# Dot-product attention over field pairs: the first tile in four field blocks, the last tile's softmax in two parts, and unread products between the first transposes

## The chip, the cores and the metric

The kernel runs on one core of one Trainium2 chip. The metric is the time of one execution on the device, in microseconds. A core has five engines that run side by side: PE (TensorE, matmuls and transposes, with PEld its weight loads), DVE (VectorE), ACT (ScalarE), POOL (GpSimd, which here issues the gathers) and SP (SyncE, which here issues the other DMAs). They synchronise by semaphores. The matmul results go to PSUM, eight banks of 512 fp32 values on each of 128 partitions.

## What is computed

```python
# BATCH 512 rows, 33 tables (fields), 128 wide
e = stack([tbl_f[ids[:, f]] for f in range(33)], axis=1)      # [512, 33, 128]
row, col = np.triu_indices(33, k=1)                            # 528 pairs
inner = e[:, row] * e[:, col]
fm = relu(einsum('bpd,ad->bpa', inner, attn_W) + attn_b)
scores = einsum('ba,bpa->bp', gnn, fm)
attn = softmax(scores, axis=1)
attn_output = einsum('bp,bpd->bd', attn, inner) * 100.0
h = concatenate([gnn, attn_output, gnn], axis=1)
y = relu(relu(h @ W_top1 + b_top1) @ W_top2 + b_top2) @ W_top3
```

## The kernel before

**Tiles and steps.** The 512 rows are four tiles of 128. A tile has 32 steps ("quads", `n` counts all 128 steps, `k` is the step within its tile) of four rows with all 528 pairs each, so 2112 columns. The pairs of a row are written as 16 shifts of a ring of 33 fields: the product of shift s and field i is field i times field i+s+1, and the row in `emb` is 49 wide, since its first 16 fields stand there again behind the 33.

**One step.** DVE forms the products into `prod` (L294), ACT copies 1416 of the 2112 columns rounded into `high` (L467), DVE puts the rest of those into `low` (L313). PE multiplies the other 696 columns by `wT` directly (L580, two matmuls, each two passes), and the 1416 as three banks of 472 by three matmuls each (L595, "split"). ACT applies the relu (L473, L481, L485) into `fm_x` and `fm_y`. After every second step PE runs the scores of two steps (L617): each of the four rows of a step goes to its own group of 32 partitions, with a 32-column window of `diag` as weights, so a row's scores accumulate in one partition of the banks `SCX` and `SCY` over the whole tile.

**Order.** Each engine runs a hand-written sequence. In a step PE does `direct(n+1)`, perhaps four transposes of the next tile's gathered fields (L561, steps `X_SLOTS`) or a y multiply of the tile before (L628, steps `Y_SLOTS`), then `split(n)` and after even steps `score(n // 2 - 1)`. DVE does `product(n+2)`, perhaps parts of the softmax of the tile before (maximum in step 2, scale in step 4: L344 to L360), then `low_part(n+1)` and perhaps the y products (L325); the y sum (L333) comes a step later. ACT does `high_part(n+1)`, `relu_x(n+1)`, perhaps a copy of transposed fields to `emb` (L424), then `relu_y(n)`.

**Softmax and y.** The scaled weights are written into `square` as a matrix per row, stored to DRAM by SP (L203), and come back four rows at a time as block-diagonal matrices `ymat`, with the gathered rows in `yrows` (L219, L222). A y event handles 16 rows: PE multiplies (L628), DVE multiplies by the lower fields and sums (L325, L333) into `zT`. The last tile has no next tile to hide this in: its softmax follows the last score, and after the MLP of the other 384 rows (L658, L668, L676) PE runs its 32 stacks (L704), DVE four products and four sums (L399, L407), and then come the last 128 rows' layers.

**Start.** POOL gathers the first tile's 33 fields one after another (L265). PE transposes them in groups of four as they land, ACT copies each group to `emb` and repeats the first 16. DVE forms the products of the first two steps in two pieces, 12 and 21 of 33 columns wide, the second when all fields are there.

## Time and profile before

| | |
|---|---|
| median of three runs | 655.96 us (655.63 to 656.03) |
| the profiled execution, its own time | 655.3 us |
| its span, first to last instruction | 653.5 us |
| mean granted TensorE clock | 0.997 |
| PE busy | 606.0 us (93%) |
| DVE busy | 556.2 us (85%) |
| ACT busy | 515.4 us (79%) |
| POOL busy | 209.1 us (32%) |
| first products on PE | 48.96 us |
| last score products | 619.02 us |

The span is what the profile covers, and the execution's own time is 1.8 us longer. Busy time says how long an engine had an instruction under way; the chain that ended last says which of them set the end. Matmuls overlap, so the mean duration of one is longer than the distance to the next. The granted clock has two levels here, 1.2 and 2.4 GHz, and 1.0 is the higher.

### The profile page before, as it was taken

Reading aid. Unit: us, or ns where it says so; the run is one execution under the profiler, and the core shown is the slowest. Engines: PE = TensorE matmul, PEld = TensorE weight load, DVE = VectorE, ACT = ScalarE, POOL = GpSimd, SP = SyncE. Lnnn points to the kernel's source line nnn. Section 1 sums busy time; section 2 is a strip of 40 time slices with the busy share of each in tenths; the row PEclk is TensorE's granted clock in tenths of the full one; section 3 lists DMA queues with packets and bytes.
Section 4 is the critical chain, followed back from the end, with each engine's and each line's share of the span. In section 5 each row is a group of like instructions: output and inputs, shape, how many; then the busy total and the mean of one; then the engine's idle time right before and its main releaser. Section 6 shows DMA issues by size and latency. Waiting matters only on the chain.

```text
span 653.5 us, 10699 instructions
## 1 busy us (share of the span) xinstructions
PE 606.0 (93%) x4177; PEld 426.2 (65%) x4177; DVE 556.2 (85%) x340; ACT 515.4 (79%) x614; POOL 209.1 (32%) x143
## 2 busy tenths in 40 slices
PE   2229999999999999999999999999999999999995
PEld 1116676666666677677766777676766777677665
DVE  2028999899999999999999999999999999999525
ACT  2327899998889989998789989988789788878631
POOL 6765888488882667650000000000000000000200
PEclk9999999999999999999999999999999999999998
DMA  2123111311114221214000110001002800010020
GB/s 62 53 74 118 37 30 33 145 27 32 33 33 170 67 70 44 55 49 150 0 1 36 41 42 22 20 21 22 2 1 68 236 21 21 21 42 2 1 65 1
DMA packets 40467, 32.10 MB, mean 49 GB/s; under 512 B 22433, under 2 KB 35873, under 8 KB 39906
## 3 DMA queue, kind: packets, MB, share of 16 engines
q1 hardware_dynamic: 35618, 14.37, 8.7%
q0 software_dynamic: 4800, 17.05, 8.2%
q8 instruction: 34, 0.56, 0.4%
q14 instruction: 15, 0.12, 0.1%
HBM read 20.85 MB, written 10.55 MB: 48 GB/s over the span
## 4 chain that ended last, share of the span: by engine, by line
PE 91%; POOL 4%; issue 2%; DVE 1%; DMA 1%; ACT 1%; DVEq 0%
PE pp L595 38%; PE pp L580 26%; PE pp L617 19%; POOL rows L265 4%; PE pp L628 3%; PE pp L561 2%; PE pp L658 1%; PE pp L668 1%; DVE prod L399 1%; PE pp L704 1%; DVE zT L407 1%; DMA rows<-in_tbl_dram,ids_sb 0%; DMA ids_sb<-in_ids_dram 0%; PE pp L676 0%; DVE prod L294 0%
## 5 line engine op out<-in xcount | busy, mean ns | idle before, releaser
L294 DVE TENSOR_TENSOR prod<-emb 128x2112 f32<-128x2112 f32 (+2 forms) x130 | 302.0, 2324 | 48.3 <-ACT emb L424 37.6
L265 POOL DMA_INDIRECT rows<-in_tbl_dram,ids_sb x132 | 202.5, 1534 | 79.8 <-issue 36.6
L313 DVE TENSOR_TENSOR low<-prod,high 128x1416 fp32r<-128x1416 f32 x128 | 208.5, 1629 | 18.5 <-ACT high L467 17.6
L580 PE MATMUL pp<-prod,wT 128*128 128x348 f32 x512 | 181.2, 476 | 3.2 <-DVE prod L294 2.2
L467 ACT ACTIVATE high<-prod 128x1416 fp32r<-128x1416 f32 x128 | 179.5, 1403 | 1.7 <-DVE prod L294 1.7
L595 PE MATMUL pp<-high,w_hi 128*128 128x472 f32 x384 | 170.6, 444 | 0.0
L481 ACT ACTIVATE fm_y<-pp,attn_b_sb 128x944 f32<-128x944 f32 x128 | 134.1, 1048 | 41.6 <-PE pp L595 41.6
L595 PE MATMUL pp<-high,w_lo 128*128 128x472 f32 x384 | 144.8, 377 | 0.0
L595 PE MATMUL pp<-low,w_hi 128*128 128x472 f32 x384 | 144.8, 377 | 0.0
L580 PEld LDWEIGHTS pp<-prod,wT 128*128 128x128 f32 x512 | 92.4, 191 | 71.1 <-issue 41.5
L473 ACT ACTIVATE fm_x<-pp,attn_b_sb 128x696 f32<-128x696 f32 x128 | 107.9, 843 | 34.6 <-PE pp L580 34.4
L274 POOL MEMSET emb<- 128x4096 f32 x1 | 3.5, 3522 | 316.4 <-DVE zT L333 316.4
L617 PE MATMUL pp<-fm_y,diag 128*32 128x354 f32 x1024 | 99.7, 460 | 0.0
L485 ACT ACTIVATE fm_y<-pp,attn_b_sb 128x472 f32<-128x472 f32 x128 | 84.6, 661 | 0.0
L595 PEld LDWEIGHTS pp<-high,w_hi 128*128 128x128 f32 x384 | 72.5, 189 | 16.2 <-issue 1.3
L595 PEld LDWEIGHTS pp<-high,w_lo 128*128 128x128 f32 x384 | 72.7, 189 | 15.3 <-issue 0.2
L595 PEld LDWEIGHTS pp<-low,w_hi 128*128 128x128 f32 x384 | 72.3, 188 | 10.6
L617 PE MATMUL pp<-fm_x,diag 128*32 128x174 f32 x1024 | 62.8, 317 | 1.1 <-ACT fm_y L485 1.1
L424 ACT ACTIVATE emb<-pp 128x512 f32<-128x512 f32 (+1 forms) x36 | 37.0, 1029 | 28.0 <-PE pp L561 28.0
L617 PEld LDWEIGHTS pp<-fm_x,diag 128*32 128x32 f32 x1024 | 26.7, 108 | 43.7 <-issue 43.4
L561 PE MATMUL pp<-ident,rows 128*128 128x128 f32 x132 | 24.6, 313 | 30.9 <-DMA rows<-in_tbl_dram,ids_sb 30.9
L561 PEld LDWEIGHTS pp<-ident,rows 128*128 128x128 f32 x132 | 18.2, 159 | 41.3 <-DMA rows<-in_tbl_dram,ids_sb 34.5
(53 smaller groups left out, 223.8 us busy)
## 6 DMA issues: line engine op xcount, KB each, us to landing
rows_scratch<-rows POOLq DMA_DIRECT2D x4, 2048.0 KB, 6.6
yrows<-rows_scratch SPq DMA_DIRECT2D x24, 256.0 KB
rows<-in_tbl_dram,ids_sb POOLq DMA_INDIRECT x132, 3.1
square_scratch<-square SPq DMA_DIRECT2D x4, 528.0 KB, 2.7
ymat<-square_scratch SPq DMA_DIRECT2D x96, 16.0 KB
rows<-in_W_top_dram SPq DMA_DIRECT2D x1, 768.0 KB, 4.6
rows<-in_W_top_dram SPq DMA_DIRECT2D x1, 512.0 KB, 5.7
emb<-square_scratch SPq DMA_DIRECT2D x4, 128.0 KB, 3.8
```

The source lines that it names most:

```text
L265: pool.indirect_dma_start(out=rows[:, f, :], out_offset=None, in_=tables[f], in_offset=bass.IndirectOffsetOnAxis(ap=ids_sb[:, t, f:f + 1], ...
L294: return nc.vector.tensor_tensor(o, a, b, ALU.mult)
L313: nc.vector.tensor_tensor(low[:, s, :].rearrange("p (c g i) -> p c g i", c=YBANKS, g=QUAD), src, high[:, s, :].rearrange("p (c g i) -> p c ...
L424: nc.scalar.activation(dst, src, ACT.Copy).then_inc(s_copied, 1)
L467: nc.scalar.activation(high[:, s, :].rearrange("p (c g i) -> p c g i", c=YBANKS, g=QUAD), src, ACT.Copy).then_inc(s_high, 1)
L473: nc.scalar.activation(fm_x[:, n % 4, :].rearrange("p (c m) -> p c m", c=XBANKS), pp[:, 0:XBANKS, 0:QUAD * XB], ACT.Relu, bias=attn_b_sb[: ...
L481: nc.scalar.activation(fm_y[:, n % 3, 0:first].rearrange("p (c m) -> p c m", c=YBANKS - 1), pp[:, XBANKS:AUX - 1, 0:QUAD * YB], ACT.Relu, ...
L485: nc.scalar.activation(fm_y[:, n % 3, first:YCOLS], pp[:, AUX - 1, 0:QUAD * YB], ACT.Relu, bias=attn_b_sb[:, 0:1]).then_inc(s_reluy, 1)
L561: last = nc.tensor.transpose(pp[:, bank, c * TILE:(c + 1) * TILE], rows[:, XFIELDS * j + c, :], ident[:, :])
L580: last = nc.tensor.matmul(pp[:, c, 0:QUAD * XB].rearrange("p (g i) -> p g i", g=QUAD), wT[:, :], rhs, start=True, stop=True)
L595: last = nc.tensor.matmul(pp[:, XBANKS + c, 0:cols], w[:, :], p[:, s, c * cols:(c + 1) * cols], start=(a == 0), stop=(a == 2))
L617: last = nc.tensor.matmul(pp[32 * g:32 * g + 32, bank, 0:pairs].rearrange("p (c i) -> p c i", c=banks), diag[n // STRIP % 2][:, at:at + 32 ...
```

## The change

1. *Tile 0 in four blocks of fields.* Its 128 rows are gone through four times, in eight steps each of 16 rows. The first eight steps take the 136 pairs among fields 0 to 16, the next eight the 128 pairs of fields 0 to 15 with 17 to 24, the next those with 25 to 32, and the last eight the 136 pairs among fields 16 to 32. A step has 2176 or 2048 columns. The gathers come in nine groups (`GROUPS0`); the first product waits for five of them, that is 17 fields. The other four groups are transposed and copied in steps 2, 3, 5 and 7 (`P_SLOTS`). The next tile's transposes in tile 0 begin in step 10 instead of 6.
2. *Scores.* A score matmul now covers 264 columns in tiles 1 to 3, and 136 or 128 in tile 0, where each step has 16 of them instead of 8. Row 4k+g (no longer 32g+k) stands in partition 32g+k; the store of the square puts the rows in order. `score` waits for the relus of each of its two steps by itself. `fm_x` and `fm_y` are one buffer `fm` of four slots. In tile 0 `diag` is made for every two steps.
3. *Tile 0's softmax* is scaled into two small rings and two blocks, folded and copied to `square0`.
4. *The last tile's softmax in two parts.* After step 20 the scores so far (80 rows) are taken out, and softmax, store and loads follow in the loop; five y events come in steps 27 to 31. Tile 2's y events move to the even steps 8 to 22, and the weight sum (`W1_SLOT`) from step 28 to 25. After the last score the softmax is done again, and its tail is 12 stacks in three parts of 16 rows instead of 32 stacks in four of 32.
5. *Unread products.* Between the first transposes PE multiplies `ident` by `gT` into a bank that nobody reads, twice after the third group and once each after the fourth and fifth (`keep_busy`).

The diff, cut to its core:

```diff
+RING = FIELDS // 2 + 1
+HALVES = RING // 2
+SIDE = RING - 1
+WHOLE = Shape(QUAD, PAIRS, 87, 118)
+RINGED = Shape(4 * QUAD, RING * HALVES, 23, 30)
+CROSSED = Shape(4 * QUAD, SIDE * HALVES, 22, 28)
...
+GROUPS0 = ((0, 4), (4, 4), (8, 4), (12, 4), (16, 1), (17, 4), (21, 4), (25, 4), (29, 4))
+BEFORE = 5
+P_SLOTS = (2, 3, 5, 7)
...
+CUT = 20
-W1_SLOT = 28
+W1_SLOT = 25
...
+            def products(n):
+
+                sh, e, row, at = shape(n), emb[n // QUADS % 3], row_of(n), 0
+                if n >= QUADS:
+                    w, dims_a, dims_b, first = WIDE, [[0, SHIFTS], [1, FIELDS]], [[1, SHIFTS], [1, FIELDS]], 1
+                elif sh is RINGED:
+                    w, dims_a, dims_b, first = WIDE0, [[0, HALVES], [1, RING]], [[1, HALVES], [1, RING]], 1
+                    at = 0 if n < PHASE else BLOCK
+                else:
+                    w, dims_a, dims_b, first = WIDE0, [[1, SIDE], [0, HALVES]], [[0, SIDE], [1, HALVES]], \
+                        BLOCK + 1 + HALVES * (n // PHASE - 1)
...
+                if n == 0:
+                    dve.wait_ge(s_copied, 1 + BEFORE)
+                    dve.wait_ge(s_emb, REPEATS // 2)
+                elif n == PHASE:
+                    dve.wait_ge(s_copied, PRO - 2)
+                elif n == 2 * PHASE:
+                    dve.wait_ge(s_copied, PRO)
...
+            def keep_busy(n):
+
+                pe.wait_ge(s_split_w, 2)
+                for _ in range(n):
+                    nc.tensor.matmul(pp[:, 0, :], ident[:, :], gT[:, :], start=True, stop=True)
+
+            for g in range(BEFORE):
+                if g >= 2:
+                    pe.wait_ge(s_copied, g)
+                first_transposes(g, XBANKS + g % 2)
+                if g >= 2:
+                    keep_busy(2 if g == 2 else 1)
...
+            store_square(TILES - 1)
+            for j in range(CUT_EVENTS):
+                y_loads(TILES - 1, j)
+            sp.wait_ge(s_y, YEVENTS * (TILES - 1) + CUT_EVENTS)
+            store_square(TILES)
...
-            for g in range(0, TSTACKS, TGROUP):
-                bank, step = (AUX - 1, SCX)[g // TGROUP % 2], g // TGROUP
...
+            for j in range(TPARTS):
+                for c in range(YSTACKS):
```

On PE at the program's start (gT x ident is the unread product). Before:

```order
L561 MATMUL pp<-ident,rows 128x128 x33
L580 MATMUL pp<-prod,wT 128x348 x4
L595 MATMUL pp<-high,w_hi 128x472
```

And now, with what each waits for:

```order
L731 MATMUL pp<-ident,rows 128x128 [waits s_first2,s_copied]
L731 MATMUL pp<-ident,rows 128x128 x3
L738 MATMUL pp<-gT,ident 128x512 [waits s_split_w]
L738 MATMUL pp<-gT,ident 128x512
L731 MATMUL pp<-ident,rows 128x128 [waits s_first3,s_copied]
L731 MATMUL pp<-ident,rows 128x128 x3
L738 MATMUL pp<-gT,ident 128x512 [waits s_split_w]
L731 MATMUL pp<-ident,rows 128x128 [waits s_first4,s_copied]
L738 MATMUL pp<-gT,ident 128x512 [waits s_split_w]
L757 MATMUL pp<-prod,wT 128x368 [waits s_prod,s_copied,s_split_w]
```

Seventeen transposes stand ahead of the first direct product instead of 33, with four unread products among them; one of these stands between the fourth group's transposes and the fifth's.

On DVE around the softmax of tile 0, in step 4 of tile 1. Before:

```order
L294 TENSOR_TENSOR prod<-emb 128x2112
L352 RECIPROCAL inv_total<-total 128x1
L357 TENSOR_SCALAR square<-expd,inv_total 128x16x33
L360 TENSOR_TENSOR square<-square 128x16x16
L313 TENSOR_TENSOR low<-prod,high 128x1416
```

And now:

```order
L386 TENSOR_TENSOR prod<-emb 128x2112 [waits s_low,s_xmm]
L460 RECIPROCAL inv_total<-total 128x1 [waits s_exp]
L455 TENSOR_SCALAR gnn_sb<-expd,inv_total 128x8x17 [waits s_inv]
L455 TENSOR_SCALAR zT<-expd,inv_total 128x8x17
L455 TENSOR_SCALAR ytmp<-expd,inv_total 128x16x8 x2
L487 TENSOR_TENSOR gnn_sb<-gnn_sb 128x8x8 [waits s_fold0]
L487 TENSOR_TENSOR zT<-zT 128x8x8
L490 COPY ytmp<-gnn_sb 128x16x16 [waits s_fold0]
L490 COPY ytmp<-zT 128x16x16
L412 TENSOR_TENSOR low<-prod,high 128x1416 [waits s_ymm,s_high]
```

Nine operations stand between a product and the low part behind it where there were three.

On DVE from step 28 of the last tile to the end. Before (L399 and L407 are the tail's products and sums):

```order
L387 TENSOR_TENSOR rows<-rows 128x512 [waits s_mlpload]
L294 TENSOR_TENSOR prod<-emb 128x2112 [waits s_low,s_xmm]
L313 TENSOR_TENSOR low<-prod,high 128x1416 [waits s_ymm,s_high]
L325 TENSOR_TENSOR ytmp<-emb,pp 128x512 [waits s_z,s_y]
L333 TENSOR_REDUCE zT<-ytmp 128x16 [waits s_ymul]
L313 TENSOR_TENSOR low<-prod,high 128x1416 [waits s_ymm,s_high]
L344 TENSOR_REDUCE neg_max<-scores 128x1 [waits s_sc_out]
```

And now:

```order
L386 TENSOR_TENSOR prod<-emb 128x2112 [waits s_low,s_xmm]
L437 TENSOR_REDUCE zT<-ytmp 128x16 [waits s_ymul]
L412 TENSOR_TENSOR low<-prod,high 128x1416 [waits s_ymm,s_high]
L429 TENSOR_TENSOR ytmp<-emb,pp 128x512 [waits s_z,s_y]
L437 TENSOR_REDUCE zT<-ytmp 128x16 [waits s_ymul]
L412 TENSOR_TENSOR low<-prod,high 128x1416 [waits s_ymm,s_high]
L429 TENSOR_TENSOR ytmp<-emb,pp 128x512 [waits s_z,s_y]
L437 TENSOR_REDUCE zT<-ytmp 128x16 [waits s_ymul]
L429 TENSOR_TENSOR ytmp<-emb,pp 128x512 [waits s_z,s_y]
L437 TENSOR_REDUCE zT<-ytmp 128x16 [waits s_ymul]
L448 TENSOR_REDUCE neg_max<-scores 128x1 [waits s_sc_out]
```

Every one of the last steps now has a y product (L429) and a y sum (L437) of the last tile's own rows.

## Rows read from the trace of the kernel before

**Rows 1.** The page: busy time by engine; the chain that ended last, by engine.

```profile
PE 606.0 (93%) x4177; PEld 426.2 (65%) x4177; DVE 556.2 (85%) x340; ACT 515.4 (79%) x614; POOL 209.1 (32%) x143
...
PE 91%; POOL 4%; issue 2%; DVE 1%; DMA 1%; ACT 1%; DVEq 0%
```

**Rows 2.** Timeline of the start: start, us, engine, line, operation, out and in, count, idle before.

```profile
23.39 0.94 POOL L265 DMA_INDIRECT rows<-in_tbl_dram,ids_sb  x1 [0.30 <-issue]
...
24.74 1.12 PE L561 MATMUL pp<-ident,rows 128*128 128x128 f32 x4 [3.84 <-DMA rows<-in_tbl_dram,ids_sb]
...
48.96 2.66 PE L580 MATMUL pp<-prod,wT 128*128 128x348 f32 x4 [2.17 <-DVE prod L294]
```

**Rows 3.** Chain that ended last, tile 0: start, us, what. L617 is the score.

```profile
64.01 1.92 PE pp L617 x30
...
72.36 1.92 PE pp L617 x32
...
81.12 1.92 PE pp L617 x32
...
201.05 1.92 PE pp L617 x32
```

**Rows 4.** Chain that ended last, pieces of two steps of the last tile.

```profile
516.73 1.38 PE pp L580 x4
518.11 0.89 PE pp L628 x8
...
520.96 1.18 PE pp L580 x4
522.14 1.94 PE pp L595 x9
```

**Rows 5.** Groups by line, shapes apart: count, busy us, mean ns of one, idle before.

```profile
L294 DVE TENSOR_TENSOR prod<-emb 128x2112 f32<-128x2112 f32 x126 | 297.1, 2358 | 10.7
L313 DVE TENSOR_TENSOR low<-prod,high 128x1416 fp32r<-128x1416 f32 x128 | 208.5, 1629 | 18.5 <-ACT high L467 17.6
L265 POOL DMA_INDIRECT rows<-in_tbl_dram,ids_sb x132 | 202.5, 1534 | 79.8 <-issue 36.6 <-PE pp L561 26.7 <-DMA rows_scratch<-rows 12.6
...
L424 ACT ACTIVATE emb<-pp 128x512 f32<-128x512 f32 x32 | 35.4, 1107 | 28.0 <-PE pp L561 28.0
...
L333 DVE TENSOR_REDUCE zT<-ytmp 128x16 f32<-128x512 f32 x24 | 16.3, 680 | 0.0
...
L360 DVE TENSOR_TENSOR square<-square 128x256 f32<-128x256 f32 x4 | 2.6, 641 | 0.1
```

**Rows 6.** Timeline of DVE in step 4 of tile 1.

```profile
212.03 2.36 DVE L294 TENSOR_TENSOR prod<-emb 128x2112 f32<-128x2112 f32 x1
```

**Rows 7.** Chain that ended last, step 5 of tile 1: the split.

```profile
212.69 1.50 PE pp L595 x7
```

**Rows 8.** Chain that ended last, from the last score on.

```profile
618.23 0.66 ACT fm_y L485
...
619.02 1.99 PE pp L617 x32
621.01 5.36 PE pp L658 x16
...
646.14 1.96 PE pp L658 x8
```

**Rows 9.** Timeline of the end: score products and the last stacks, on PE.

```profile
619.02 0.50 PE L617 MATMUL pp<-fm_x,diag 128*32 128x174 f32 x8 [1.12 <-ACT fm_y L485]
...
619.31 0.80 PE L617 MATMUL pp<-fm_y,diag 128*32 128x354 f32 x8
...
633.92 7.31 PE L704 MATMUL pp<-emb 128*128 128x128 f32 x64
```

**Rows 10.** Busy time, granted clock (PEclk) and DMA of one stretch near the end.

```profile
646.20:649.80 3.60, 3.60 (x18) 3.60 (x19) 0.00 (x0) 1.47 (x4) 0.00 (x0) 0.53 0.00 0
```

**Rows 11.** The page: stores of the softmax square, size and us to landing.

```profile
square_scratch<-square SPq DMA_DIRECT2D x4, 528.0 KB, 2.7
```

More of the change, by code:

```diff
@@ L19, with __init__ @@
 BANK = 512
-XBANKS, XB = 2, 87
-YBANKS, YB = 3, 118
-XPAIRS = XBANKS * XB
-YPAIRS = YBANKS * YB
-XCOLS = QUAD * XPAIRS
-YCOLS = QUAD * YPAIRS
+XBANKS, YBANKS = 2, 3
+class Shape:
+    def __init__(self, rows, pairs, xb, yb):
+        assert pairs == XBANKS * xb + YBANKS * yb
+        self.rows, self.pairs, self.xb, self.yb = rows, pairs, xb, yb
+        self.xcols, self.ycols = rows * xb, rows * yb
+RING = FIELDS // 2 + 1
[4 more added lines that the diff above has]
+CROSSED = Shape(4 * QUAD, SIDE * HALVES, 22, 28)
+BLOCK = RING + HALVES
+WIDE0 = 2 * BLOCK
+PHASE = TILE // RINGED.rows
+SLOT_COLS = max(s.rows * s.pairs for s in (WHOLE, RINGED, CROSSED))
+SPLIT_COLS = YBANKS * max(s.ycols for s in (WHOLE, RINGED, CROSSED))
 AHEAD = 2
@@ L125, in field_attention_tower @@
         s_zero = sem("s_zero")
+        s_first = [sem(f"s_first{i}") for i in range(len(GROUPS0))]
         s_field = [sem(f"s_field{i}") for i in range(XEVENTS)]
@@ L362, in _ @@
-            early = XFIELDS * (XEVENTS - 2) - SHIFTS
-            dve.wait_ge(s_copied, PRO - 2)
-            for n in range(AHEAD):
-                products(n, 0, early)
-            dve.wait_ge(s_copied, PRO)
-            dve.wait_ge(s_emb, REPEATS)
-            for n in range(AHEAD):
-                products(n, early, FIELDS - early).then_inc(s_prod, 1)
+                if u > 0:
+                    dve.wait_ge(s_square_out, 16 * u)
+                    nc.vector.memset(wrapped, 0.0).then_inc(s_clear, 1)
@@ L370, in _ @@
+            for n in range(AHEAD):
+                product(n)
             low_part(0)
@@ L609, in score @@
                 for n in (2 * m, 2 * m + 1):
-                    first, end = n % QUADS == 0, n % QUADS == QUADS - 1
-                    for bank, fm, pairs, banks, b in ((SCX, fm_x, XPAIRS, XBANKS, XB), (SCY, fm_y, YPAIRS, YBANKS, YB)):
-                        slots = 4 if bank == SCX else 3
-                        for g in range(QUAD):
-                            at = 32 + 32 * (QUAD * (n % STRIP) + g) - n % QUADS
-                            rhs = AP(tensor=fm, offset=(n % slots) * QUAD * pairs + g * b,
-                                     ap=[[slots * QUAD * pairs, 128], [QUAD * b, banks], [1, b]])
-                            last = nc.tensor.matmul(
-                                pp[32 * g:32 * g + 32, bank, 0:pairs].rearrange("p (c i) -> p c i", c=banks),
-                                diag[n // STRIP % 2][:, at:at + 32], rhs,
-                                start=first, stop=end)
+                    pe.wait_ge(s_relux, n + 1)
@@ new lines, in score @@
+                    pe.wait_ge(s_reluy, n + 1)
+                    sh, phase, width = shape(n), PHASE if n < QUADS else QUADS, min(shape(n).pairs, PAIRS // 2)
+                    for r in range(0, sh.rows, QUAD):
+                        first = r == 0 and (n % phase == 0 or n == cut)
+                        end = r == sh.rows - QUAD and (n % phase == phase - 1 or n == cut - 1)
+                        for c in range(sh.pairs // width):
+                            if n >= QUADS:
+                                bank, col = SCX + c, 0
+                            else:
+                                bank = SCY if n >= 3 * PHASE else SCX
+                                col = 0 if n // PHASE in (0, 3) else RINGED.pairs + CROSSED.pairs * (n // PHASE - 1)
+                            for g in range(QUAD):
+                                row, at = row_of(n) + r + g, n % 4 * SLOT_COLS + (r + g) * sh.pairs + c * width
+                                rhs = AP(tensor=fm, offset=at, ap=[[4 * SLOT_COLS, 128], [1, width]])
+                                window = 32 + 32 * (row % STRIP) - row // QUAD
+                                last = nc.tensor.matmul(pp[32 * g:32 * g + 32, bank, col:col + width],
+                                                        diag[strip_of(n) % 2][:, window:window + 32], rhs,
+                                                        start=first, stop=end)
```

441 lines of the change are left out of this document (271 added, 170 removed).

## The prediction

> **What bounds the kernel now.** I read the page first: PE is busy 93% of the span and the chain that ended last is 91% PE, while DVE is busy 85% and ACT 79% [rows 1]. So inside the main loop a change pays only in PE time, and elsewhere only where PE waits. The timeline and the chain show two such places. At the start PE does no product until 48.96 us: 33 gathers leave POOL one every 1.24 us (0.94 plus 0.30 idle), and the first products wait for all of them [rows 2]. At the end 32.5 us pass between the last score products (619.02, 1.99 long) and the end of the span at 653.5 [rows 8]; from 633.92 on it is the last tile's 32 stacks, four DVE products and four DVE sums, then the last layers [rows 9]. Between the two, one pass over two steps costs PE 8.35 us, and 8.76 with four transposes in it [rows 3]; its pieces are 1.38 and 1.18 (direct), twice 1.94 (split), 1.92 (score), and 0.89 more for a y multiply [rows 3, 4].
>
> **Start.** The first product now needs fields 0 to 16 only. Group 3's last gather was issued at 22.14, one pitch before the 23.39 of field 16, and its transposes began at 24.74, so 2.6 us after issue; field 16 lands at about 26.0 [rows 2]. Ahead of its transpose PE now has one unread product of 512 columns. Cold it takes about 1.7 us (from 2.66 us for four passes of 348 columns at the start: 1.91 ns per column, two passes) and half of that warm. So that transpose runs at 26.2 (warm) to 27.6 (cold), its 256-element copy takes some 0.6 us (512 elements: 1.11 [rows 5]), and the first DVE product starts between 27.2 and 28.8. I take 27.6, since two unread products and the transposes around them keep PE busy nearly without a break from 19.8 us on, longer than the short work after which four passes took 1.38 us there instead of the first 2.66 [rows 2, 4]. From there DVE sets the pace: product 2176 elements, 2.42 us, and low part 1440, 1.65 (1.05 ns per element from the 2112 and 1416 rows [rows 5]), about 4.1 us per step. Product 0 ends at 30.0, product 1 at 32.4, low 0 at 34.1, and low 2, which the split ahead of the first score waits for in its third matmul, at 42.2; the first score starts at 44.1. It was at 64.01 [rows 3]: **-19.9 us** (between -17.5, the clock stays low and the unread products only delay, and -20.3).
>
> Late arrivals are covered. Gathers 21 to 32 now run beside DVE, where their mean is 1.53 instead of 0.94 [rows 5]; even at 1.84 a piece the last lands at some 53 us, and PE wants it in step 7, at about 64. If that cover went, each microsecond late would be one on PE.
>
> **Tile 0's loop.** Columns are redistributed, not reduced. Direct: 368 or 352 columns for 348; at 0.85 ns per column and pass (174 columns in 0.147, below) that is 16 x 4 x (20 + 4) x 0.85 = +1.3 us. Split: 480 or 448 for 472: at 0.215 us for 472 (1.94 by nine) 16 x 9 x (8 - 24) x 0.46 ns is -1.0, or zero if weight loads set it; I take -0.7. Score: the last score's rows show eight 174-column products (two rounds of four column groups) in 0.29 us and eight of 354 in 0.60 [rows 9]: 0.85 ns per column and no fixed part. Eight rounds of 136 or 128 columns then cost 0.92 or 0.87 per step for 0.89: +0.3. Transposes: twelve more fall after the first score (three groups of 0.41 each [rows 3]): +1.2. **Sum +2.1 us**, bounded by 0.9 and, if no round can be shorter than the 0.147 that the trace shows, +10. ACT gets four copies, two repeats and a dozen small diagonals more in this tile, some 8 us of the 29 that it has idle there [rows 1].
>
> **First softmax.** DVE's scaling grows from three operations to nine, by some 1.2 us (four scales of 128 to 136 elements, two sums of 64, two copies of 256, at 1 to 2 ns each and about 0.15 apiece). In the kernel before the product after it ran from 212.03 to 214.39 [rows 6], and PE wanted it after the split that starts at 212.69 and takes 1.94, at 214.63 [rows 7]: cover 0.24 us. So **+1.0 us** (0 to 1.3).
>
> **Last tile's loop.** Five y multiplies move from the tail into PE's loop: 5 x 0.89 = +4.45 [rows 4]. The extra softmax, 2.4 us of DVE, and the weight sum, 0.6, come in steps 22 to 25, behind eight passes with a y event each in which DVE has 9.2 us of work for PE's 9.24, and in steps 27 to 29 DVE has 5.3 for PE's 5.06. What DVE does ahead of PE, about 2 us, absorbs most: **+1.1 us** (0 to 3). The scaling comes in step 24, its store lands in 2.7 us [rows 11], and SP then issues the loads of events 0 and 1; behind them in SP's queue stand only this tile's later loads and the second store, which is not wanted before the loop's end. I count event 0 ready some 4 us before step 27; without that cover each microsecond would be one on PE. The score of the last but one step no longer waits for the last relu (618.23 plus 0.66 [rows 8]): **-0.96**, half of 1.92.
>
> **Tail.** The PE work between the last score and the stacks stays, 12.9 us from 621.01 to 633.92 [rows 8, 9]. Then DVE has three pairs of 512 elements (0.68 each, 0.60 apart [rows 5]) behind a first PE part of 1.0 us: 5.1 us, where the kernel before took 12.2, from 633.92 to 646.14: **-7.1 us**. The stack load shrinks from 4096 to 1536 pieces, so it can't come later. PE's gap ahead of the last layers falls from 4.9 us (633.92 plus 7.31, to 646.14) to 2.4. In the kernel before the granted clock was 0.53 from 646.2 to 649.8 [rows 10], right after that gap; if PE stays at full clock the 1.96 us of the first eight matmuls become about 1.0, and the relus behind them save a little more: **-1.3** (0 to -1.5).
>
> Sum: -19.9 + 2.1 + 1.0 + 4.45 + 1.1 - 0.96 - 7.1 - 1.3 = **-20.6 us**. The profiled execution took 655.3 (span 653.5), the median of three runs is 655.96, 0.7 more; on the median this is 635.4.
>
> **Rivals.** (a) *The clock stays low at the start*: the unread products only delay, and the first directs take 2.7 us each: -17.5 for -19.9, 637.7. Chance 0.13. (b) *Rounds have a floor of 0.147 us*: 16 x 8 x (0.032 + 0.038) = +9 on the score products, 644. For it: no row shows a shorter one. Against: 128-column y multiplies follow each other every 0.11 us [rows 4]. Chance 0.09. (c) *DVE becomes the bound of tile 0's later steps*: the crossed products repeat one operand element by element, and no row has that. The nearest, the sum of the wrapped square with a strided operand, has 256 elements in 641 ns [rows 5], 1.93 ns each beyond a fixed 0.15. At that price 2048 elements cost 4.1 us, DVE's step 5.7 against PE's 4.28: 16 x 1.4 = +22 us, **657, slower**. It decides from 1.3 us more per crossed step. Against it: the products before repeat whole runs at the full rate. Chance 0.04. (d) *PE can't issue the short score products fast enough.* A pass over two steps issues 64 score matmuls in tile 0 instead of 32. If the 1.92 us of 32 were issue, 60 ns each, tile 0 would pay 16 x 1.92 = +31 us: **666, slower**, from 1.3 us more per pass on. Rows 9 speak against: eight in 0.29 us. Chance 0.04. (e) *Last tile*: loads for y event 0 late, or DVE behind by 3 to 5 us: 638 to 640. Chance 0.06.
>
> On (d): the Trainium skill, "TensorE: Matmul & The Clock Gate", section "Wait — 56ns, not 53.3ns?", says that without hardware decoding the sequencer spends about 62 ns on every matmul, which would bind for short ones. By that rule the result would be that of (d). The trace disagrees: eight in 0.29 us is 36 ns each.
>
> **Chances and range.** Forecast as summed 0.64, the rivals as given. A measurement of this kernel can tell 0.2% (1.3 us) from no change. Forecast, (a), (b) and (e) are faster: 0.92; (c) with 0.03 and (d) with 0.04 are slower: 0.07; the rest of (c) falls within: 0.01. The range reaches from 632.5 (DVE holds nothing up, split gains in full) to 645, taking in (a), (b) and (e).
>
> **What would show it.** First DVE product at 27 to 29 us and matmuls of the first direct step 0.3 us apart (clock up) or 0.6. First score near 44 us. Passes in tile 0 of 8.4 to 8.6 us, 0.41 more with transposes; rounds of score products 0.115 us. DVE's crossed products near 2.3 us. No PE gap ahead of the y multiplies of steps 27 to 31. From the last score to the end about 24 us, and the granted clock at 1.0 after the last DVE sum. The prediction is wrong if tile 0's passes are longer than 9 us or if the first score starts after 47 us.

## The result, and the profile after

The kernel after took **648.81 us**, the median of four runs (647.9 to 649.34); the kernel before, on the same chip, 656.0. The ratio is 0.9881, 95% interval 0.9867 to 0.9895. So it is faster by 7.2 us where 20.6 had been forecast, and the time lies above the range. The profiled execution took 648.83 and spans 647.0.

The page of the kernel after, against [rows 1] and [rows 11]: busy time by engine, the chain that ended last by engine, and the stores of the last three tiles' squares (four, since the last tile's is stored twice). PE's part of the chain fell from 91% to 82%, and DMA's rose from 1% to 4%. The third row has lost its last number, the 2.7 us to landing.

```profile
PE 613.1 (95%) x4697; PEld 442.9 (68%) x4697; DVE 559.7 (86%) x359; ACT 518.3 (80%) x626; POOL 233.4 (36%) x143
...
PE 82%; issue 5%; DMA 4%; DVE 3%; POOL 2%; ACT 1%; SPq 1%; DVEq 0%; ACTq 0%
...
square_scratch<-square SPq DMA_DIRECT2D x4, 528.0 KB
```

Where the time went can be read at five points of the chain: the start of the first score (64.01 before), of the 17th (201.05, both [rows 3]), of the 45th (454.52 before), the end of the last one (621.01, [rows 8]) and the end of the span. The third and fourth columns are measured differences to the kernel before in profiled executions. "Plain" is an experiment below, the same kernel with one store mended.

| stretch | forecast, us | kernel after, us | "plain", us |
|---|---|---|---|
| start, to the first score | -19.9 | -18.55 | -18.6 |
| tile 0's loop, to the 17th score | +2.1 | +1.7 | +1.7 |
| first softmax and tiles 1 and 2, to the 45th | +1.0 | -0.4 | -0.4 |
| to the end of the last score | +4.6 | **+10.4** | +3.6 |
| from there to the end | -8.4 | **+0.3** | -8.4 |
| sum | -20.6 | -6.5 | -22.1 |

The first three lines held within 1.4 us each. The whole miss is in the last two. This is the chain that ended last in the last tile of the kernel after (start, duration, what):

```profile
573.16 10.37 DMA square_scratch<-square
583.54 0.39 SPq L284
...
585.47 1.71 DMA ymat<-square_scratch
...
587.32 2.04 PE pp L813 x8
589.36 3.54 PE pp L772 x9
```

The first store of the last tile's square is 10.37 us on its way. Only then can SP issue the loads of event 0, and PE's y multiply of step 27 (L813) starts at 587.32, 3.44 us after the direct ahead of it. It then takes 2.04 us and the split behind it 3.54, against 0.89 and 1.94 in [rows 4]. The store of tile 2's square stands in the same chain, 10.39 us from 481.74 on, and it too holds up a y multiply: from the 47th score to the 52nd are 43.4 us, 42.6 in "plain", so it costs some 0.7 us. The same chain in the tail, and SP's timeline there (start, us from issue to issued, line):

```profile
614.22 5.36 PE pp L846 x16
...
626.22 1.09 PE pp L846 x8
627.30 4.79 issue
632.10 5.37 PE pp L889 x24
...
640.69 3.37 PE pp L856 x14
```

```profile
618.25 0.52 SPq L267 DMA_DIRECT2D square_scratch<-square  x1
628.63 1.85 SPq L314 DMA_DIRECT2D emb<-square_scratch  x4
```

The second store goes out at 618.25, and the matrix loads that wait for it at 628.63: 10.4 us again. PE is through with its other work at 627.30 and waits 4.79 us, which the chain puts down to "issue"; SP's rows tell what it waited for. Four stretches of the kernel after show what a wait costs beyond itself. The columns are length, busy time and count of PE, PEld, DVE, ACT and POOL, granted clock (the seventh number in each row), DMA share and GB/s:

```profile
29.66:36.50 6.84, 5.76 (x10) 2.96 (x11) 6.74 (x4) 3.74 (x4) 5.92 (x4) 0.50 0.11 29
586.00:592.80 6.80, 5.48 (x18) 4.95 (x19) 4.51 (x4) 1.04 (x1) 0.00 (x0) 0.50 0.45 104
630.40:637.20 6.80, 5.10 (x24) 5.13 (x24) 1.97 (x3) 0.00 (x0) 0.00 (x0) 0.50 0.13 20
640.60:644.00 3.40, 3.35 (x16) 3.31 (x16) 0.00 (x0) 0.55 (x3) 0.00 (x0) 0.50 0.00 0
```

The first three follow stretches in which PE had nothing to do (2.49, 3.44 and 4.79 us), the fourth comes 1.1 us behind one of 2.06 us, and in each the clock is 0.50 of full speed, 1.2 GHz. So the wait in the loop costs more than its 3.44 us: 1.15 are added on the y multiply and 1.60 on the split behind it. In the tail the kernel after takes 8.7 us more than "plain" from the last matmul ahead of the wait to the end (19.7 for 11.0): 7.2 up to the last layers, and 1.5 in these, which run at half clock here and at full clock in the trace of "plain".

### The profile page after: what moved, and what is told of

Its sections match the earlier page's. It is cut to its first block, busy times and chain, and to the rows that moved or that the text cites. A ratio compares the mean times of both kernels' runs of the same rounds, so it can differ in the third digit from the quotient of the medians.

```text
span 647.0 us, 11747 instructions
## 1 busy us (share of the span) xinstructions
PE 613.1 (95%) x4697; PEld 442.9 (68%) x4697; DVE 559.7 (86%) x359; ACT 518.3 (80%) x626; POOL 233.4 (36%) x143
## 4 chain that ended last, share of the span: by engine, by line
PE 82%; issue 5%; DMA 4%; DVE 3%; POOL 2%; ACT 1%; SPq 1%; DVEq 0%; ACTq 0%
PE pp L772 34%; PE pp L757 23%; PE pp L803 17%; PE pp L813 4%; DMA square_scratch<-square 3%; POOL rows L329 2%; DVE low L412 2%; PE pp L723 2%; PE pp L856 1%; PE pp L846 1%; PE pp L889 1%; DVE prod L386 1%; ACT fm L619 1%; DMA ymat<-square_scratch 1%; SPq L287 0%
## 5 line engine op out<-in xcount | busy, mean ns | idle before, releaser
L619 ACT ACTIVATE fm<-pp,attn_b_sb 128x944 f32<-128x944 f32 (+8 forms) x384 | 311.1, 854 | 81.6 <-PE pp L772 45.4
L412 DVE TENSOR_TENSOR low<-prod,high 128x1416 fp32r<-128x1416 f32 (+2 forms) x128 | 207.7, 1623 | 22.1 <-ACT high L611 20.8
L757 PE MATMUL pp<-prod,wT 128*128 128x348 f32 (+2 forms) x512 | 183.2, 480 | 3.7 <-DVE prod L386 2.5
L611 ACT ACTIVATE high<-prod 128x1416 fp32r<-128x1416 f32 (+2 forms) x128 | 178.4, 1394 | 2.6 <-DVE prod L386 2.6
L772 PE MATMUL pp<-high,w_hi 128*128 128x472 f32 (+2 forms) x384 | 169.1, 440 | 0.0
L772 PE MATMUL pp<-high,w_lo 128*128 128x472 f32 (+2 forms) x384 | 144.6, 377 | 0.0
L772 PE MATMUL pp<-low,w_hi 128*128 128x472 f32 (+2 forms) x384 | 144.3, 376 | 0.0
L803 PE MATMUL pp<-fm,diag 128*32 128x264 f32 (+2 forms) x2560 | 127.8, 344 | 0.1
L803 PEld LDWEIGHTS pp<-fm,diag 128*32 128x32 f32 x2560 | 72.8, 109 | 47.6 <-issue 17.1
L329 POOL DMA_INDIRECT rows<-in_tbl_dram,ids_sb x33 | 43.3, 1313 | 11.4 <-issue 9.7
L813 PEld LDWEIGHTS pp<-ymat,yrows 128*128 128x128 f32 x232 | 30.9, 195 | 11.2 <-issue 5.4
L813 PE MATMUL pp<-ymat,yrows 128*128 128x128 f32 x232 | 31.7, 281 | 3.9 <-DMA ymat<-square_scratch 3.9
L429 DVE TENSOR_TENSOR ytmp<-emb,pp 128x512 f32<-128x512 f32 x29 | 19.7, 681 | 4.1 <-PE pp L813 4.1
L437 DVE TENSOR_REDUCE zT<-ytmp 128x16 f32<-128x512 f32 x29 | 19.7, 681 | 0.1
```

What stands on the lines that cost most here:

```text
L329: pool.indirect_dma_start(out=rows[:, f, :], out_offset=None, in_=tables[f], in_offset=bass.IndirectOffsetOnAxis(ap=ids_sb[:, 0, f:f + 1], ...
L412: nc.vector.tensor_tensor(low[:, s, 0:YBANKS * sh.ycols].rearrange("p (c g i) -> p c g i", c=YBANKS, g=sh.rows), split_pairs(n), high[:, s ...
L429: nc.vector.tensor_tensor(ytmp[:, at % 2, :].rearrange("p (b h i) -> p b h i", h=2, i=SIDE), lower(t, row), pp[:, AUX, :].rearrange("p (b ...
L611: nc.scalar.activation(high[:, s, 0:YBANKS * sh.ycols].rearrange("p (c g i) -> p c g i", c=YBANKS, g=sh.rows), split_pairs(n), ACT.Copy).t ...
L619: return nc.scalar.activation(dst, src, ACT.Relu, bias=attn_b_sb[:, 0:1])
L757: last = nc.tensor.matmul(pp[:, c, 0:sh.xcols].rearrange("p (g i) -> p g i", g=sh.rows), wT[:, :], rhs, start=True, stop=True)
```

## The experiments

**Theory and rivals.** The diff replaced the store's destination, one tile's rows in order, by rows 4 apart, written as 4 blocks of 32 rows. Theory A: the size 4 of the destination's outermost dimension lets only few DMA engines share the store. Theory B: rows 4 apart in scratch are slow, however they are written. Theory C: other traffic is in the way. The Trainium skill, "DMA: Bandwidth & Descriptors", section "Rules for kernel authors", says that an outermost dimension of a size below 16 confines a transfer to at most that many of the 16 engines. The traces below agree: a store in 4 blocks takes 10.3 us to land, in one run of 128 rows 2.7. That is theory A, and it stood against this change from the start; the prediction didn't weigh it.

**1. The kernel before with 4 blocks of 32 rows.**

```diff
-                sp.dma_start(square_dram[t][:, FIELDS:SQUARE], square[:, FIELDS:SQUARE])...
+                dst = AP(tensor=square_dram, offset=t * TILE * SQUARE + FIELDS,
+                         ap=[[32 * SQUARE, 4], [SQUARE, 32], [1, SQUARE - FIELDS]])
+                sp.dma_start(dst, square[:, FIELDS:SQUARE])...
```

> The kernel before with one edit: the store of the softmax square has the same bytes at the same addresses, but its destination is written as 4 blocks of 32 rows, so that its outermost dimension has the size 4 instead of 128. Theory A (the store of the kernel after is slow because its outermost dimension has the size 4): this store, too, takes some 10.4 us to land instead of 2.7; in the tail it was issued at 625.04, so the matrix loads go out at 635.7 and not at 627.8, the stacks start at about 642 and not at 633.9, and the time rises by 8 to 11 us, to 664 to 667. Theory B (what is slow in the kernel after is the order of addresses: rows 4 apart in scratch): nothing changes, 2.7 us and 656. Theory C (other traffic slows it): nothing changes either.

Measured: 656.61 against 656.95, ratio 1.000 (0.999 to 1.0011), landing 2.7 us. As I had put it, theory A fell. But blocks of 32 rows that lie end to end are one run of 128 rows, so they may have been merged before the transfer was made. The experiment did not separate the theories; number 5 does, with blocks that can't be merged.

**2. Four transfers instead of one, same addresses.**

```diff
-                sp.dma_start(dst, square0 if u == 0 else square[:, FIELDS:SQUARE])...
+                for g in range(QUAD):
+                    dst = AP(tensor=square_dram, offset=(t * TILE + g) * SQUARE + first,
+                             ap=[[QUAD * SQUARE, 32], [1, n]])
+                    sp.dma_start(dst, src[32 * g:32 * g + 32, :])...
```

> The changed kernel, with its store of the square issued as four transfers of 32 partitions each, rows 4 apart as before; the outermost dimension of each is 32. Theory A: each lands in 3 us or so, all four within 4.5 us of the first issue; the 3.4 us wait ahead of the y multiply of step 27 goes, and with it the low clock behind it (5.9 us together), the stacks of the tail start at about 627.3 on the old scale instead of 632.1 and with a full clock: 648.8 - 5.9 - 4.8 - 1.9 = 636.2, between 634.5 and 638.5. Theory B (scattered rows are slow): the landing stays near 10 us and the time at 648 to 649. Theory C (other traffic in the loop): the tail's store, with nothing beside it, is slow all the same in the run of after, so C is weak; it expects some 643.

Measured: **634.25 us**, ratio 0.9666 (0.9646 to 0.9685), 0.25 below the range that I gave theory A. Rows of this kernel's timeline of SP: the four stores are issued within 1.71 us and the next load goes out 3.5 us after the first.

```profile
572.42 1.71 SPq L269 DMA_DIRECT2D square_scratch<-square  x4
575.96 0.38 SPq L286 DMA_DIRECT2D yrows<-rows_scratch  x1
```

Same rows, same addresses, same traffic beside them: theories B and C are out as the cause of the 10.4 us.

**3. Plain order, the rows landing in other places.** This leaves out the order of the rows, so its attention weights belong to other rows.

```diff
-                         ap=[[SQUARE, QUAD], [QUAD * SQUARE, 32], [1, n]])
+                         ap=[[SQUARE, TILE], [1, n]])
```

> The changed kernel with its store in the plain order of 128 rows, one after the other, outermost dimension 128. This leaves out the order of the batch rows that the change needs (the softmax of one batch row lands in the place of another), so the attention weights are used for the wrong rows; every instruction and every transfer stays. Theories A and B: it lands in 2.7 us and the time is 634.5 to 638.5. Theory C: near 649. With the four transfers beside it, it tells what four issues cost against one, by A 0.5 us or less in each of two places.

Measured: 634.59 us, landing 2.7, ratio 0.9664 (0.9644 to 0.9684). Four issues cost nothing that can be seen against one. The kernel before took 656.9 us beside this run, as beside runs 2 and 4, and not 656.0.

**4. Plain order, and readers that know it.** This computes the whole result.

```diff
-                         ap=[[SQUARE, QUAD], [QUAD * SQUARE, 32], [1, n]])
+                         ap=[[SQUARE, TILE], [1, n]])
...
-                return AP(tensor=square_dram, offset=row * SQUARE + first,
-                          ap=[[lane, LOWER], [STACK * SQUARE, n], [1, LOWER]])
+                at = row // TILE * TILE + 32 * (row % STACK) + row % TILE // STACK
+                return AP(tensor=square_dram, offset=at * SQUARE + first,
+                          ap=[[lane, LOWER], [SQUARE, n], [1, LOWER]])
```

> The changed kernel, its store of the square in the plain order of partitions (outermost dimension 128), and the loads behind it take their rows from where they then lie. Nothing is left out. It is the base of the three beside it. The kernel with the plain store alone took 634.59 us and the one with four transfers 634.25, so the theory that the store alone was at fault gives 634.4, 633.5 to 635.3. If the loads are faster or slower with neighbouring rows instead of rows 4 apart, the loads ahead of the y multiplies of the last tile tell it; I expect no difference.

Measured: 634.03 us, ratio 0.9661 (0.9642 to 0.968). It is the "plain" of the table above.

**5 and 6. Blocks that can't be merged: 4 of 32 rows and 8 of 16.** On the plain kernel, with readers to match (the diff shows 4 blocks; with 8 it reads 17 and 16):

```diff
-                         ap=[[SQUARE, TILE], [1, n]])
+                         ap=[[33 * SQUARE, 4], [SQUARE, 32], [1, n]])
```

> The kernel with the plain store, with one row of scratch left empty after every 32, so that the destination is 4 blocks of 32 neighbouring rows that can't be merged into one run of 128 (in the run of the kernel before with 4 blocks of 32 they could be, and the landing stayed at 2.7 us). Theory A (the size 4 of the outermost dimension that is left after merging sets how many engines share the store): it lands in some 10.4 us, and all of the loss of the changed kernel is back: 648 to 649.5. Theory B (rows 4 apart are slow, however they are written): it lands in 2.7 us and the time is 634.4.

> The same with an empty row after every 16: 8 blocks. Theory A, with the landing in inverse proportion to the blocks: 10.4 x 4 / 8 = 5.2 us. In the loop event 0's loads still land before step 27 wants them (store at 572.4, landed by 577.9, loads by 581.9, wanted at 583.0 in the run with the plain store); in the tail the stacks come 0 to 1 us later: 634.4 to 635.6. Theory A2 (8 blocks are enough for all engines): 2.7 us. Theory B: 2.7 us and 634.4.

Measured: **647.55** (0.9838 to 0.9871) and **635.51** (0.9661 to 0.9693). With 4 blocks that is 0.45 below the range I gave, but 13.5 us of the loss are back. The landing in their chains, first with 4 blocks, then with 8:

```profile
573.35 10.29 DMA square_scratch<-square
```

```profile
571.35 6.15 DMA square_scratch<-square
```

Neighbouring rows, and still 10.3 us: it is the 4, not the addresses. 8 blocks take 6.15, more than the 5.2 of an inverse proportion. The DMA view of a window around one such store says more: packets, and their share of 16 engines' time. First the kernel after, 573:584; then 8 blocks, 610.5:617; then the plain kernel, 572:576; then the four transfers of run 2, 572:576.

```profile
DMA packets 133, 0.56 MB, mean 51 GB/s; under 512 B 4, under 2 KB 4, under 8 KB 132
...
q1 hardware_dynamic: 132, 0.54, 17.0%
```

```profile
DMA packets 136, 0.54 MB, mean 83 GB/s; under 512 B 8, under 2 KB 8, under 8 KB 136
...
q1 hardware_dynamic: 136, 0.54, 31.0%
```

```profile
DMA packets 144, 0.54 MB, mean 135 GB/s; under 512 B 16, under 2 KB 16, under 8 KB 144
...
q1 hardware_dynamic: 144, 0.54, 32.5%
```

```profile
DMA packets 192, 0.54 MB, mean 135 GB/s; under 512 B 64, under 2 KB 64, under 8 KB 192
...
q1 hardware_dynamic: 192, 0.54, 50.6%
```

Each store has 128 packets, one per row, and beside them 4, 8 or 16 small ones: as many as the outermost dimension has, up to 16. The four transfers of run 2, with an outermost dimension of 32 each, have 64, four times 16. I take these for one completion each of the engines that took part. That reading is an inference, but the landing times go with it.

**7 and 8. One half of the mending each.** Four transfers for the loop's stores only, then for the tail's only:

```diff
+        def in_four(u):
+            return u < TILES
```

```diff
+        def in_four(u):
+            return u == TILES
```

> The changed kernel with four transfers for each store inside the loop, while the tail's store stays one transfer with an outermost dimension of 4. By the traces of the changed kernel the loop's stores cost 5.85 us in the last tile (3.44 us of wait ahead of the y multiply of step 27 and the low clock behind it) and 0.5 us at step 8: 648.8 - 6.3 = 642.5, between 641.5 and 643.5. If the stall only moved (something else late in step 27), the time stays above 645.

> The other half: only the tail's store is four transfers. With the loop's 6.3 us left in, the rest of the 14.6 us between the changed kernel and the one with four transfers everywhere should go: 648.8 - 8.2 = 640.6, between 639.6 and 641.6. If the two losses overlap, the two halves together give less than 14.6; if the clock in the tail depends on the loop's, more.

Measured: 642.21 (0.9759 to 0.9789) and 640.62 (0.9745 to 0.9775). Against the 648.81 of the kernel after they gain 6.6 and 8.2, together 14.8; both at once gained 14.6. Taken from the ratios to the kernel before, which was up to 0.9 us slower beside these runs, it is 7.0, 7.9 and 14.1. So the two losses add, to within the 1 to 1.5 us that such differences are uncertain by.

**9. The second part of the change undone.** On the plain kernel, one softmax for the last tile and all 32 stacks in the tail. Tile 2's y events and the weight sum stay where the change put them:

```diff
-CUT = 20
+CUT = 0
...
-                if t == TILES - 1 and k == CUT + 2:
-                    softmax_max(t)
```

> The kernel with the plain store, with the second part of the change undone: one softmax for the last tile, behind its last score, and all 32 stacks in the tail, in eight parts of 512 elements (the kernel before had four of 1024). Nothing is left out of the result. By the terms of the forecast and what the traces showed of them: the loop gets 4.6 us shorter (five y multiplies, DVE, the wait of the second last score), the tail 8.4 us longer than with three parts, less 1.1 since the first part is half as long as that of the kernel before: 634.0 - 4.6 + 7.3 = 636.7, between 636 and 638. If the softmax in two parts gains nothing beside its loop cost: 634 or less. The start and tile 0 (the first part of the change) are then worth 656.9 less that time, about 19 us.

Measured: 635.47 us, ratio 0.9687 (0.9667 to 0.9708), 1.4 above the plain kernel, with intervals that overlap, and 0.5 below the range that I had given. Its chain, from the end of the last score on and at the last layers:

```profile
601.47 5.36 PE pp L831 x16
...
625.54 1.60 PE pp L831 x8
```

From 601.47 to the end of its span at 632.9 are 31.4 us, the plain kernel has 24.1 there: 7.4, about as expected. But its loop is 5.1 us shorter from the 45th score on (165.07 for 170.13), not 4.6. That leaves 2.3 us for the softmax in two parts by the traces, of which 0.8 went again at the start, where this execution had its first direct at full clock (1.52 us) and its first score at 44.59. By the medians it is 1.4, within the noise. With the slow store the kernel after stood 13.3 us above this one (648.81 to 635.47). Of the 22.9 us that the plain kernel gains, 21.0 are there without the second part: nearly all of the change's gain is its first part, the start.

**10. Without the unread products.**

```diff
-                if g >= 2:
-                    keep_busy(2 if g == 2 else 1)
```

> The changed kernel without the unread products of the start. In the run of after they raised the clock at 22.8 us, but PE then had nothing for 2.5 us ahead of the first direct, and the clock was low again from 29.7 to 36.5. Theory 1 (so they bought nothing): only the transposes of groups 3 to 5 are at the low clock, the first direct starts within 0.6 us of where it did, and the time changes by less than 1.3 us. Theory 2 (they earn what I gave them, 2.4 us of the first products at full clock): the time rises by 2 to 3 us. Theory 3 (they delay the last transposes, as they stand ahead of them): the time falls by 0.5 to 1 us.

Measured: 649.78 us (ratio 0.9878 to 0.9924), 1.0 above the kernel after, with intervals that overlap. The first score starts at 45.97 instead of 45.46. That is theory 1, less than 1.3 us. The rows of the kernel after show why (PE's timeline of the start; compare [rows 2]):

```profile
24.61 0.63 PE L731 MATMUL pp<-ident,rows 128*128 128x128 f32 x4 [1.04 <-DMA rows<-in_tbl_dram,ids_sb]
25.08 1.02 PE L738 MATMUL pp<-gT,ident 128*128 128x512 f32 x2
...
29.56 2.72 PE L757 MATMUL pp<-prod,wT 128*128 128x368 f32 x4 [2.49 <-DVE prod L386]
33.37 2.79 PE L757 MATMUL pp<-prod,wT 128*128 128x368 f32 x4 [1.08 <-ACT fm L619]
```

The products raised the clock (0.63 us for four transposes, 1.12 in [rows 2]), but they were over at 27.07, and PE had nothing until product 0 was there at 29.56. What followed ran at half clock.

**11 and 12. More unread products behind the last early transposes.** On the plain kernel:

```diff
-                    keep_busy(2 if g == 2 else 1)
+                    keep_busy((2, 1, 6)[g - 2])
```

> The kernel with the plain store and five more unread products behind the last of the early transposes (six instead of one), which fill most of the 2.5 us for which PE had nothing ahead of the first direct in the run of after. Theory 1 (the clock fell because of that gap): the first direct takes 1.4 us instead of 2.7, the second too, and the first score comes 1 to 2 us earlier than 45.4: 632.4 to 633.6. Theory 2 (DVE sets the pace of the first steps, whatever the clock): the first directs are faster but the first score stays within 0.5 us: 634.4. Theory 3 (the clock falls all the same, since the wait for the first relu between the first two directs is another gap): within 0.5 us too, with directs of 2.7 us.

> The kernel with the plain store and three more unread products behind the last early transposes (four instead of one). In the run with six, twelve passes took 5.15 us, 0.86 us per product, and ran 1.8 us beyond the moment when product 0 was there: the first direct came at 31.5 and not at 29.6, at full clock (1.45 us for four passes), and the first score at 44.47 instead of 45.38. Theory 1 (PE's late start was the only loss of that run): four products end at 29.8, the first direct starts there, and the first score comes at 43.3 to 43.7: the time is 0.7 to 1.2 us below that with six, 632.0 to 633.0. Theory 2 (DVE's low parts set the score: the third was done at 41.7 with six and stands where it stood): the first score stays at 44.2 to 44.5 and the time at 633.6. Theory 3 (the gap of 1.1 us between the first two directs drops the clock again): 634.0.

Measured: 633.57 with six (0.9621 to 0.9654) and 633.38 with four (0.9625 to 0.9653). The first directs are at full clock (1.45 us with six), and the first score comes at 44.5 and 44.1 instead of 45.4. With four the time is above the 632.0 to 633.0 that I had given. The first score can't come much earlier there: the chain of that kernel runs through DVE.

```profile
27.18 4.76 DVE prod L387 x2
31.94 1.58 DVE low L413
...
33.62 2.42 DVE prod L387
36.04 1.58 DVE low L413
...
37.72 2.44 DVE prod L387
...
40.20 1.55 PE pp L758 x4
```

This is the DVE pace that the prediction had summed, and its 44.1 is now reached. My 43.3 to 43.7 for this run forgot that direct 3 waits for product 3.

**13 and 14. Unread products at both ends, and the plain kernel again.** The traces of runs 3, 11 and 12 showed the last layers partly at half clock, those of 2 and 4 at full clock. At the start this kernel has the four products of run 12; the diff shows the end.

```diff
+            for _ in range(3):
+                nc.tensor.matmul(pp[:, SCY, 0:EARLY], ident[:, :], gT[:, 0:EARLY], start=True, stop=True)
             pe.wait_ge(s_z, YEVENTS * (TILES - 1) + CUT_EVENTS)
```

> The kernel with the plain store and four unread products at the start, with three more unread products of 384 columns between the tail's stacks and the last layers, into a bank that nobody reads, in the 2.4 us for which PE waits there for DVE's last sums. The last layers stood at full clock in the traces of the plain kernel and of the one with four transfers (0.47 for two products, 1.84 for fourteen, 0.65 for four) and partly at half in those with six and four unread products (28.9 - 25.4 = 3.5 for sixteen). Theory 1 (that gap lets the clock fall, in some executions): three products take 3 x 0.65 = 1.9 us, end before the sums do, and the last layers are always at full clock: 631.3 to 632.2, and the lowest run as in the kernel without them (631.84). Theory 2 (what falls there falls whatever PE does): 633.4. Theory 3 (they end late and delay): above 633.4.

> The kernel with the plain store once more, beside the one with unread products at both ends on the same chip. The three unread products more at the start brought the first score from 45.38 to 44.1 in the traces; the times so far, 634.03 and 633.38, have intervals that overlap. Theory 1 (1.2 us at the start and up to 1.5 at the end are both real): this kernel is 1.5 to 2.5 us above the other one. Theory 2 (only what the traces of single executions showed): 0.5 us or less.

Measured: **631.86 us**, ratio 0.9621 (0.9608 to 0.9634), five runs from 631.77 to 631.92; and 633.77 for the plain kernel (0.9644 to 0.9676), five runs from 633.18 to 635.83. The rows of PE's timeline at the end of the first of the two:

```profile
618.93 2.84 PE L890 MATMUL pp<-emb 128*128 128x128 f32 x24
621.61 2.10 PE L895 MATMUL pp<-gT,ident 128*128 128x384 f32 x6
624.13 1.13 PE L847 MATMUL pp<-zT,rows 128*128 128x128 f32 x8 [0.42 <-DVE zT L536]
625.31 2.05 PE L857 MATMUL pp<-fm,rows 128*128 128x128 f32 x16
```

PE's gap is 0.42 us, and all that follows is at full clock; its mean granted clock over the span is 1.000. It is the best version found: 24.8 us below the kernel before and some 17 below the kernel after.

## Why the prediction was wrong

**The step that failed** is in the parts on the last tile's loop and on the tail: "its store lands in 2.7 us [rows 11]", "I count event 0 ready some 4 us before step 27", and "The stack load shrinks from 4096 to 1536 pieces, so it can't come later". Rows 11 are of a store with 128 rows in one run. The diff changed that very transfer's destination to 4 blocks, and I carried the row over without asking whether it was still the same transfer. It took 10.4 us. The cover of 4 us for event 0 was sized right: in run 4 the store has landed at 575.03, and with the 3.8 us that the loads took in the kernel after, event 0 is ready at some 578.8, 4.2 us before the y multiply at 583.03. It was eaten up and 3.4 more (term: 6.6 us by run 7), and the stack load came later because what it waits for did (8.2 by run 8). The text had even said what a lost cover costs, and no rival carried it to the tail: (e) had the mechanism for the loop, and priced it at 3 to 5 us with a chance of 0.06.

**With the store mended the forecast comes close**: a gain of 22.7 and 22.9 us in runs 2 and 4 over the kernel before beside them, 20.6 forecast. Part of that is luck: the start fell short by 1.3 us, and the three stretches behind it came out 0.4, 1.4 and 1.0 better than forecast. That is no excuse, but it says which steps can be kept.

- *Start, -19.9; measured -18.55.* The first DVE product was forecast at 27.6 and came at 26.99, the first score at 44.1 and came at 45.46. Rival (a), the low clock, is what happened, though not as I had it: the clock had risen, and fell in the wait for product 0. Its price was half of what I gave it, 1.2 to 1.4 us instead of 2.4.
- *Tile 0, +2.1; measured +1.7.* Two rows of the groups with shapes apart:

```profile
L386 DVE TENSOR_TENSOR prod<-emb 128x2176 f32<-128x2176 f32 x16 | 38.7, 2425 | 20.3 <-ACT emb L557 18.9
...
L386 DVE TENSOR_TENSOR prod<-emb 128x2048 f32<-128x2048 f32 x16 | 36.7, 2293 | 1.7
```

  The crossed products take 2293 ns, 1.12 per element against 1.11 for the others: repeating one operand element by element costs nothing, and rival (c) is out. In the chain a pass's score products take 2.00 us with 136 columns (from 45.46 on below) and 1.88 with 128 (81.14): in proportion to the columns. A round takes 0.125 or 0.117 us, so there is no floor of 0.147 (b), and issue does not set them (d). By the trace's count of 64 a score product takes 31 ns; the program writes 32 `matmul` calls there, two records each, and by these it is 59 ns for 128 columns. The prediction's 36 ns were per record too: by the calls, [rows 9] show 72 ns each, which speaks neither for nor against (d). What decides is that the time follows the columns. The Trainium skill, "TensorE: Matmul & The Clock Gate", section "Wait — 56ns, not 53.3ns?", gives about 62 ns for every matmul without hardware decoding. By that figure a pass would take an estimated 4.0 us by the first count and 1.98 by the second; the measured 1.88 is below both, though only by 5% below the second, and no run here shows which way of decoding was on.

```profile
45.46 2.00 PE pp L803 x64
54.60 2.00 PE pp L803 x64
63.71 1.99 PE pp L803 x64
...
81.14 1.88 PE pp L803 x64
```

  The first two passes are 9.14 and 9.11 us long. By the prediction's own words, passes above 9 us would make it wrong; the sum over the tile did not, so that mark was set too tight.
- *First softmax, +1.0; measured -0.4 for the stretch with tiles 1 and 2.* From the reciprocal to the next low part DVE needs 1.90 us with nine operations, and 1.54 with three in the kernel before (the second rows below). So they cost 0.4 us more, not 1.2, since the short ones follow each other every 0.2 us, though each is busy for 0.35: the term was over-sized. In the chain the direct behind them takes 1.43 us (at 197.71), 1.26 in the kernel before (at 214.62), so PE lost some 0.2 us. The rest of the stretch's -0.4 is passes of 8.32 us that were 8.34 or 8.35.

```profile
191.65 0.16 DVE L460 RECIPROCAL inv_total<-total 128x1 f32<-128x1 f32 x1
191.84 0.35 DVE L455 TENSOR_SCALAR gnn_sb<-expd,inv_total 128x136 f32<-128x136 f32 x1
192.05 0.34 DVE L455 TENSOR_SCALAR zT<-expd,inv_total 128x136 f32<-128x136 f32 x1
...
193.55 1.63 DVE L412 TENSOR_TENSOR low<-prod,high 128x1416 fp32r<-128x1416 f32 x1
```

```profile
208.76 0.15 DVE L352 RECIPROCAL inv_total<-total 128x1 f32<-128x1 f32 x1
...
210.30 1.62 DVE L313 TENSOR_TENSOR low<-prod,high 128x1416 fp32r<-128x1416 f32 x1
```

- *Last tile, +4.6; measured +3.6 with the store mended.* 5.1 us come from the five y multiplies and DVE (run 9), against 5.55 forecast; the rest is 1.4 less than in the kernel before. Of this 0.9 is the score that no longer waits (from the start of the score before the last to the end of the last 7.17 us before, 6.27 in run 9), against 0.96; the other 0.5 are spread over the passes, 8.34 us before and 8.31 in run 9.
- *Tail and clock at the end, -8.4; measured -8.4 with the store mended.* The clock's part of it is not certain: some traces of kernels with the mended store have the last layers at full clock (runs 2, 4 and 14) and some not (3, 11 and 12), and only with the three unread products of run 13 were all five executions at full clock.

## What to carry to other kernels

A row of the trace prices a transfer only as long as its shape stays. When a diff rewrites an access pattern, look at the outermost dimension that is left after merging: here the size 8 cost 3.5 us of landing and the size 4 cost 7.7, and three times in this kernel that lay on the path that sets the end. Where an order is needed that a store can only write in few blocks, store it plainly and let the readers find the rows, or issue several transfers. And a wait on PE such as the two of some 2.5 us here is worth filling, since what follows it may run at half clock.

## What the runs showed that I had not expected

- Blocks that lie end to end cost nothing: 4 blocks of 32 neighbouring rows landed in 2.7 us (run 1), the same with one empty row between them in 10.3 (run 5).
- The packets take longer in blocks. From the DMA views above: 17.0% of 16 engines over 11 us are 29.9 us for 132 packets, 0.23 each, with 4 blocks; 31.0% over 6.5 us are 32.2 for 136, 0.24 each, with 8; 32.5% over 4 us are 20.8 for 144, 0.14 each, with the plain store. The four transfers of run 2, rows 4 apart, come to 50.6% over 4 us, 32.4 us for 192. So wherever the rows don't lie end to end the store takes 30 to 32 us of engine time instead of 20.8, whatever the number of engines. With 8 blocks that is why it lands only after 6.15 us, more than twice the 2.7 of the plain one, although by the count of small packets half of the engines work. Why it takes more engine time there stays open.
- The same gap does not always cost the same. Behind the 2.5 us that PE waits for product 0, the first direct took 2.72 us in the kernel after, 2.50 in run 3, 1.93 in run 4 and 1.52 in run 9. Five executions of the plain kernel lay between 633.18 and 635.83 (run 14), at mean granted clocks of 0.995 to 0.989. With the start's gap filled (run 12) four of five took 633.36 to 633.54 at 0.997, and one 631.84 at 1.000; with both filled (run 13) all five took 631.77 to 631.92 at 1.000. So the gap ahead of the last layers costs some 1.6 us in most executions and nothing in some, and the rest of the spread goes with the gap at the start. Why the clock falls in one execution and not in the next stays open.
